# The first attention of a four-layer block rewritten: float32r score parts in two row halves, projections that come out transposed, two-bank PSUM slots

**Profiler page.** How to read it: one execution, slowest core, us unless ns; L and a number is a source line. 1 busy time by engine, 2 the same in 40 slices (tenths; PEclk the granted TensorE clock), 3 DMA queues, 4 the chain that set the end, 5 groups by cost and what they waited for, 6 DMA issues and landing times. The chain is left out here.

```text
span 1914.1 us, 27600 instructions
## 1 busy us (share of the span) xinstructions
PE 1539.5 (80%) x10060; PEld 901.4 (47%) x10060; DVE 1068.3 (56%) x1899; ACT 841.4 (44%) x1180; POOL 424.3 (22%) x376
## 2 busy tenths in 40 slices
PE   5888988898727999994889999999999973555444
PEld 3445544453626888883443544535545431222222
DVE  5666776664353344443544555445554525878873
ACT  3555555554203333331333435334343344667763
POOL 1111111120022232210220211202111011555543
PEclk9899999999757999998989999999999987778877
DMA  5111000000413564433210100001000031000000
GB/s 215 35 35 35 11 34 23 34 1 2 158 50 112 179 214 145 164 113 111 83 30 6 36 12 25 13 23 37 12 24 2 2 112 48 11 11 11 12 21 22
DMA packets 38289, 106.48 MB, mean 56 GB/s; under 512 B 4400, under 2 KB 14640, under 8 KB 34224
## 3 DMA queue, kind: packets, MB, share of 16 engines
q1 hardware_dynamic: 29696, 85.41, 12.4%
q0 software_dynamic: 5760, 18.88, 3.2%
q10 hardware_dynamic: 2736, 0.86, 0.2%
HBM read 81.28 MB, written 23.07 MB: 55 GB/s over the span
## 5 line engine op out<-in xcount | busy, mean ns | idle before, releaser
L508 DVE TENSOR_REDUCE w_neg_max<-ps 128x2 f32<-128x512 f32 x256 | 173.2, 689 | 113.8 <-PE ps L700 112.0
L608 ACT ACTIVATE w_probs<-ps 128x512 f32<-128x512 f32 (+1 forms) x256 | 131.8, 544 | 152.3 <-PE ps L720 152.3
L508 DVE TENSOR_REDUCE c_neg_max<-ps 128x2 f32<-128x512 f32 x256 | 165.1, 683 | 15.1 <-PE ps L689 14.3
L608 ACT ACTIVATE c_probs<-ps 128x512 f32<-128x512 f32 x256 | 131.0, 619 | 46.2 <-PE ps L717 45.9
L689 PE MATMUL ps<-c_kT,c_qT 96*128 96x256 bf16 x512 | 98.9, 285 | 20.8 <-DVE c_neg_max L508 13.7
L696 PE MATMUL ps<-w_kT,w_qT 99*64 99x256 bf16 x1024 | 106.2, 288 | 6.6 <-DVE w_neg_max L508 4.2
L1644 PE MATMUL ps<-f_w,f_xqT 128*128 128x512 bf16 x256 | 83.8, 500 | 32.3 <-DVE f_h L1519 23.3
L700 PE MATMUL ps<-w_mask_q,identb 128*128 128x512 bf16 x256 | 101.5, 396 | 0.0
L717 PE MATMUL ps<-w_qT,w_kT 102*128 102x512 bf16 (+1 forms) x256 | 90.8, 357 | 9.2 <-DVE w_neg_max L508 5.2
L717 PE MATMUL ps<-c_qT,c_kT 99*128 99x512 bf16 x256 | 85.2, 388 | 10.3 <-DVE c_neg_max L508 8.2
L720 PE MATMUL ps<-w_mask_k,identb 128*128 128x512 bf16 (+1 forms) x256 | 90.1, 354 | 0.0
(11 more groups left out here) (298 smaller groups left out, 3588.6 us busy)
## 6 DMA issues: line engine op xcount, KB each, us to landing
m_wgu<-in_m_wgu SPq DMA_DIRECT2D x8, 1408.0 KB, 6.2
y_d<-m_y SPq DMA_DIRECT2D x8, 1280.0 KB, 6.2
c_w_raw<-in_f_w SPq DMA_DIRECT2D x8, 1024.0 KB, 4.8
m_w_raw<-in_f_w SPq DMA_DIRECT2D x8, 1024.0 KB, 7.4
m_wd<-in_m_wd SPq DMA_DIRECT2D x8, 768.0 KB, 7.0
c_ctxT<-in_ctxT SPq DMA_DIRECT2D x8, 512.0 KB, 3.5
m_rows_d<-m_xn SPq DMA_DIRECT2D x8, 512.0 KB, 5.6
w_d<-m_w_int SPq DMA_DIRECT2D x8, 512.0 KB, 3.7
```

The lines of the kernel that those rows point to most:

```text
L508: nc.vector.tensor_reduce(neg_max[:, t, h:h + 2], bank(*j).rearrange("p (h k) -> p h k", h=2), AX.X, ALU.max, negate=True).then_inc(done[j ...
L608: nc.scalar.activation(weights(n), src, ACT.Exp).then_inc(done[jobs.slot(j)], 1)
```

**Old kernel.**

| What | us |
|---|---|
| median of three runs (1912.3 to 1917.28) | 1914.3 |
| the profiled execution | 1915.91 |
| its span in the profile | 1914.1 |
| PE / DVE / ACT / POOL busy in the span | 1539.5 / 1068.3 / 841.4 / 424.3 |
| row maxima of the first attention on DVE, 256 instructions | 165.1 |
| exponentials of the first attention on ACT, 256 instructions | 131.0 |

**Computes.**

```python
x = x + jnp.tanh(g_xattn[0]) * _L0_xattn_ref(_layernorm(x, axis=-1), ctx_2048, ctx_2048, ...)
x = x + jnp.tanh(g_ffn[0]) * _L0_ffn_ref(_layernorm(x, axis=-1), ...)
x = x + jnp.tanh(g_xattn[1]) * _L1_xattn_ref(_layernorm(x, axis=-1), ctx_2048, ...)
x = x + jnp.tanh(g_ffn[1]) * _L1_ffn_ref(_layernorm(x, axis=-1), ...)

def _L0_xattn_ref(q, k, v, Wq, Wk, Wv, Wfc, bfc):
    qh = (q @ Wq.T).reshape(N, S_, HEADS, HEAD_DIM).transpose(0, 2, 1, 3)
    kh = (k @ Wk.T).reshape(N, S_, GROUPS, HEAD_DIM).transpose(0, 2, 1, 3)
    vh = (v @ Wv.T).reshape(N, S_, GROUPS, HEAD_DIM).transpose(0, 2, 1, 3)
    kh = jnp.repeat(kh, GROUP_HEADS, axis=1)
    vh = jnp.repeat(vh, GROUP_HEADS, axis=1)
    score = jnp.einsum('bhqd,bhkd->bhqk', qh, kh) / math.sqrt(HEAD_DIM)
    attn = jax.nn.softmax(score, axis=-1)
    out = jnp.einsum('bhqk,bhkd->bhqd', attn, vh)
    out = out.transpose(0, 2, 1, 3).reshape(N, S_, EMBED)
    return out @ Wfc.T + bfc
```

**Modification.** The first attention gets a function of its own, `cross_attention`; the windowed attention keeps the old one. q is projected with the weights as the stationary operand, so that it comes out as features by tokens, for pairs of key/value heads; k likewise. ScalarE writes a float32r high part, VectorE the float32r rest, and twelve SBUF-to-SBUF transfers per batch put hi, hi, lo (q) and hi, lo, hi (k) of 16 features each into rows 0 to 47 and 64 to 111. A score matmul uses one of these row halves, and the two halves write different banks. Two rows instead of three hold the negated maxima. The PSUM slots are three of two banks each, so a reduction or an exponential covers 1024 columns of PSUM instead of 512. The copy of the attention output goes from VectorE to ScalarE, and projections and output steps stand in another order. The value product and the large projections remain float32.

```diff
-WORK, O_BANK = 6, 6
+WORK, O_BANK, SLOTS = 6, 6, 3
...
+def cross_attention(nc, own, sb, sem, io, ps, x, ident, identb, gates, neg_half, kept, work):
+
+    gate = gates[:, 0:1]
+    HI, LO, TOP = slice(0, 2 * HD), slice(2 * HD, 3 * HD), 3 * HD
+    ALL = TOP + 2
+    PAIRS_G, UNITS, RING, LAG = GROUPS // 2, 16, 6, 2
...
+    q_hi, q_lo = (sb("c_q_" + n, [P, PAIRS_G, SEQ], F32R) for n in ("hi", "lo"))
+    k_hi, k_lo = (sb("c_k_" + n, [P, SEQ], F32R) for n in ("hi", "lo"))
+    v_tok = [sb(f"c_v_tok{i}", [P, BT, GROUPS, SLOT]) for i in range(2)]
+    qT = [sb(f"c_qT{i}", [P, REP, PAIRS_G, SEQ], F32R) for i in range(2)]
+    kT = [sb(f"c_kT{i}", [P, PAIRS_G, SEQ], F32R) for i in range(2)]
...
+    def units(numbers):
+
+        out = []
+        for n in numbers:
+            out.append(("s", n, 0))
+            if n % 2 and n > LAG:
+                out.append(("pv", (n - LAG) // 2, 0))
+        return out
+
+    EARLY = 12
+    maxima = steps("p1", range(UNITS), 1)
+    late = units(range(EARLY, UNITS)) + steps("pv", [UNITS // 2 - 1], 0)
+    order = steps("norm", [0], 2) + merge(units(range(EARLY)), maxima, steps("norm", [1, 2], 2) + steps("xn", [0], 2)) \
+        + steps("mtr", [0], 1) + merge(late, steps("q", [0], 2) + steps("otr", [0], 0)[:0]) \
+        + steps("qspread", [0], 2) + steps("kv", [0], 2) + steps("otr", range(BT), 0) + steps("otr2", [0], 0) + steps("fc", [0], 0) \
+        + steps("wsum", [0], 2) + steps("stats", [0], 0)
+    jobs = Jobs(SLOTS, ("xn", "q", "kv", "p1", "mtr", "s", "otr", "otr2", "fc"), order, BATCH, [0] * SLOTS)
+    work.count[0:SLOTS] = jobs.total()
...
+    def banks(*job):
+        s = 2 * jobs.slot(job)
+        return ps[:, s:s + 2, :]
...
+                if what == "qspread":
+                    sp.wait_ge(q_lo_done, b + 1)
+                    j = ("s", UNITS - 1)
+                    if not (isinstance(b, int) and b < 2):
+                        sp.wait_ge(full[jobs.slot(j)], jobs.before(b - 2, j) + 1)
+                    for rt in range(2):
+                        rows = slice(64 * rt, 64 * rt + 64)
+                        for at, part in ((0, q_hi), (HD, q_hi), (2 * HD, q_lo)):
+                            at += 64 * rt
+                            sp.dma_start(qT[par][at:at + HD, :, :, :].bitcast(F32), part[rows, :, :].bitcast(F32)).then_inc(q_spread, 16)
+                if what == "kv":
+                    sp.wait_ge(k_lo_done, b + 1)
+                    for rt in range(2):
+                        rows = slice(64 * rt, 64 * rt + 64)
+                        for at, part in ((0, k_hi), (HD, k_lo), (2 * HD, k_hi)):
+                            at += 64 * rt
+                            sp.dma_start(kT[par][at:at + HD, :, :].bitcast(F32), part[rows, :].bitcast(F32)).then_inc(k_spread, 16)
...
+                if what == "q":
+                    j = ("q", n)
+                    dve.wait_ge(q_hi_done, b + 1)
+                    nc.vector.scalar_tensor_tensor(out=q_lo[:, :, :].rearrange("p g n -> p (g n)"),
+                                                   in0=banks(*j).rearrange("p a n -> p (a n)"), scalar=QSCALE,
+                                                   in1=q_hi[:, :, :].bitcast(F32).rearrange("p g n -> p (g n)"),
+                                                   op0=ALU.mult, op1=ALU.subtract).then_inc(q_lo_done, 1)
+                    dve.wait_ge(q_lo_done, b + 1)
+                    nc.vector.memset(settle[:, 1:2], 0.0).then_inc(done[jobs.slot(j)], 1)
...
+                if what == "p1":
+                    j = ("p1", n)
+                    t, gi, ip = p1_of(n)
+                    dve.wait_ge(full[jobs.slot(j)], jobs.before(b, j) + 1)
+                    nc.vector.tensor_reduce(neg_max[:, t, :, 2 * ip:2 * ip + 2, gi], banks(*j).rearrange("p r (i k) -> p r i k", i=2),
+                                            AX.X, ALU.max, negate=True).then_inc(done[jobs.slot(j)], 1)
...
+                if what == "q":
+                    j = ("q", n)
+                    act.wait_ge(full[jobs.slot(j)], jobs.before(b, j) + 1)
+                    act.wait_ge(q_spread, b * 96)
+                    nc.scalar.activation(q_hi[:, :, :].rearrange("p g n -> p (g n)"), banks(*j).rearrange("p a n -> p (a n)"),
+                                         ACT.Copy, scale=QSCALE).then_inc(q_hi_done, 1)
...
+                if what == "mtr":
+                    j = ("mtr", n)
+                    act.wait_ge(full[jobs.slot(j)], jobs.before(b, j) + 1)
+                    act.wait_ge(max_spread, b * 64)
+                    nc.scalar.activation(max_hi[:, :], banks(*j)[0:HEADS, 0, 0:SEQ], ACT.Copy).then_inc(max_hi_done, 1)
+                    act.wait_ge(max_hi_done, b + 1)
+                    for rt in range(2):
+                        row = 64 * rt + TOP
+                        act.dma_start(qT[par][row:row + 1, :, :, :].bitcast(F32), max_hi[16 * rt:16 * rt + 16, :].bitcast(F32)).then_inc(max_spread, 16)
+                    act.wait_ge(max_lo_done, b + 1)
+                    for rt in range(2):
+                        row = 64 * rt + TOP + 1
+                        act.dma_start(qT[par][row:row + 1, :, :, :].bitcast(F32), max_lo[16 * rt:16 * rt + 16, :].bitcast(F32)).then_inc(max_spread, 16)
+                if what == "s":
+                    j = ("s", n)
+                    act.wait_ge(full[jobs.slot(j)], jobs.before(b, j) + 1)
+                    nc.scalar.activation(probs[:, n % RING, :, :], banks(*j), ACT.Exp).then_inc(done[jobs.slot(j)], 1)
+                if what == "pv" and n % 2:
+                    at = n // 2
+                    act.wait_ge(pv_done, b * 4 + at + 1)
+                    nc.scalar.activation(oT[:, at // 2, at % 2, :], ps[:, O_BANK + at % 2, :], ACT.Copy).then_inc(o_done, 1)
...
+                    free(("q", n), outs=[("xn", n)])
+                    for gi in range(PAIRS_G):
+                        for k in range(KT):
+                            op = nc.tensor.matmul(banks("q", n)[:, gi // 2, gi % 2 * SEQ:gi % 2 * SEQ + SEQ], wq[:, k, gi, :],
+                                                  xnT[:, k, :], start=(k == 0), stop=(k == KT - 1))
...
+                    if n == 0:
+                        if isinstance(b, int) and b == 0:
+                            pe.wait_ge(padded, 4)
+                        pe.wait_ge(q_spread, b * 96 + 96)
+                        pe.wait_ge(k_spread, b * 96 + 96)
+                    free(("p1", n))
+                    for e in range(2):
+                        for rt in range(2):
+                            rows = slice(64 * rt, 64 * rt + TOP)
+                            op = nc.tensor.matmul(banks("p1", n)[:, rt, e * SEQ:e * SEQ + SEQ],
+                                                  qT[par][rows, 2 * ip + e, gi, t * P:t * P + P], kT[par][rows, gi, :],
+                                                  start=True, stop=True)
+                    op.then_inc(full[jobs.slot(("p1", n))], 1)
...
+                    half, ip, kb, go = unit_of(n)
+                    if n == 0:
+                        pe.wait_ge(max_spread, b * 64 + 64)
+                    free(("s", n))
+                    for rt in range(2):
+                        rows = slice(64 * rt, 64 * rt + ALL)
+                        op = nc.tensor.matmul(banks("s", n)[:, rt, :], kT[par][rows, 2 * half + go, kb * P:kb * P + P],
+                                              qT[par][rows, 2 * ip:2 * ip + 2, 2 * half + go, :], start=True, stop=True)
+                    op.then_inc(full[jobs.slot(("s", n))], 1)
...
-        layer(attention, work=work, windowed=False)
+        layer(cross_attention, work=work)
...
-        "c_wq": rows(L0_xattn_Wq.T),
-        "c_wkv": rows(np.concatenate([L0_xattn_Wk.T, L0_xattn_Wv.T], 1)),
+        "c_wq": q_pairs(L0_xattn_Wq.T),
+        "c_wk": k_pairs(L0_xattn_Wk.T),
+        "c_wv": rows(L0_xattn_Wv.T),
```

More of the change, by code:

```diff
@@ L1747, in out_heads, with q_pairs, k_pairs @@
         return w.reshape(HALVES, ROWS, REP, HD, -1).swapaxes(1, 2).reshape(w.shape)
+    def q_pairs(w):
+        return rows(w.reshape(-1, GROUPS // 2, 2, REP, HD).transpose(0, 1, 2, 4, 3).reshape(w.shape)).reshape(P, KT, GROUPS // 2, P)
+    def k_pairs(w):
+        return rows(w.reshape(-1, GROUPS // 2, 2, HD).transpose(0, 2, 3, 1).reshape(w.shape))
     def parts(a):
```

261 lines of the change are left out of this document (added).

**Forecast.** PE was taken to bound the first attention. Maxima stretch of 25 us plus tail of 26 made about 51 us a round, a gain of 1 to 2, plus a few us at the start: 1900 us, between 1855 and 1945.

**Effect.** New time over old: 1.0303, so slower.

The changed kernel takes 1972.28 us (median of four runs, 1971.7 to 1977.53), the kernel before 1915.79 us on the same chip: 56.5 us more, a ratio of 1.0303 with a 95% interval of 1.0278 to 1.0327. The prediction was 1900 us, between 1855 and 1945.

A forecast was written before the change was run, and what follows sets the result against it.

The forecast's parts named there:

- The serial order and the sum for the tail: Each round of the first attention: 25 us of maxima bound by DVE, then 26 us of PE tail, about 51 us.
- The output projection: In the tail of each round, on PE: stays float32 and costs 3.6 us as before.
- PE's work: First attention: without transposes of stacked parts and with two score matmuls sharing the array, PE falls to about 36 us a round.
- the rival that they don't: Scores of the first attention: float32r matmuls don't overlap; 5 us a round more would end at 1950 us; slower had 0.35.
- The transfers: Spread of about 1.5 MB of q and 0.4 MB of k per batch: should land behind the tail; 1 MB took 4.8 us.
- The rival for the other side: Transfers into 16-partition bands land slower, next maxima wait for k's: 5 us a round more, 1950 us; slower had 0.35.
- Wider slots: Maxima on DVE: half as many instructions of twice the width, about 19 us a round instead of 20.7.

**Why the prediction was wrong.**

The main cause of the measured 56.5 us is that the new order runs two halves of a round one after the other: 25 us of maxima, in which DVE sets the pace, and then a tail of 36 us, in which PE does late scores, q, k, v, the output transposes and the output projection (29 us busy) while DVE works for 5.5 us. With the order of the steps alone altered, so that seven of the sixteen maxima stood in the tail, the kernel took 1941.5 us, 30.8 less. That edit also moved four small transfers that ScalarE issued ahead of the late exponentials, behind which PE had waited 2.2 us for q in each round; how the 30.8 us divide between the two was not measured. Two further losses stand beside it. PE, left waiting between the pieces, fell to half clock: with the order kept and extra matmuls in the waits the kernel took 1952.56 us, 19.7 less. The transfers that spread q and k were waited for at the start: with four of the twelve the kernel took 1954.72 us, 17.6 less. All three edits together gave 1909.7 us, against 1916.82 of the kernel before on the same chip. (The runs with four transfers leave the low products out of the scores. With the other two edits, which leave nothing out, the kernel took 1923.93 us.)

- **The serial order and the sum for the tail, the step that failed.** The prediction saw the series and gave the stretch of the maxima 25 us; from 221.9 to 246.9 us the trace of the changed kernel shows just that. The mechanism was right, the size of the tail was not: 26 us predicted (its terms add up to 26.6 to 27.6), 36 measured. Beside the projection, told next, q, k and v took 12.8 us instead of 11 and the waits about 7 us instead of 4, while the output transposes took 3 instead of 4.
- **The output projection, the term that was mis-sized most.** It was put at 3.6 us a round. In 100 us of the trace before, the projection has 16 records and 7.1 us; they were read as two rounds, as the 64 reductions in the same 100 us suggested. A float32 matmul makes two records here, a round has 8 such matmuls, so the 16 records were one round, and the projection costs 7.1 us. At the lower clock it took 8.6. That is 5 us of the missing 10, 3.5 by the reading and 1.5 by the clock. The 100 us were not quite two rounds either: a round before was 56.2 us, not 50 to 53. That error went the other way: 51 us against 56.2 would have been a gain of 5 a round, and with 3.5 more for the projection still one of 1.7.
- **The clock, missing from the sum.** All terms were taken from a stretch with a granted clock near 1.00. The new order leaves PE waiting 2.2 us ahead of q, 1.8 and 1.1 us around the output transposes and 1.5 us behind the projection. Behind the wait ahead of q, behind those around the transposes and behind the last one, the granted clock is 0.5 to 0.6 for about 3, 3 and 7 us. q grew from 7.2 to 8.9 us and the projection from 7.1 to 8.6.
- **PE's work.** The prediction let it fall to 36 us a round. In 180 us PE is busy for 142.3 us after, 159.4 before, so 48.8 us in a round of 61.7 against 49.8 in one of 56.2. The transposes are gone, but the matmuls that stay run at a lower clock, and the row halves gave about half of what they can. Before, one 512-column score matmul or two 256-column maxima matmuls took 0.22 us from start to start, so 0.44 for the work of one step now. In the run with the altered order and extra matmuls, at full clock, a step behind a wait or behind the value product takes 0.33 or 0.34 us, but where steps are repeated one behind the other they take 0.23:

```profile
319.36 0.87 PE L1129 MATMUL ps<-c_kT,c_qT 48*128 48x256 f32 x12
320.06 1.55 PE L1147 MATMUL ps<-c_qT,c_kT 50*128 50x512 f32 x12
```

  The first row is three steps of four in 0.70 us, the second six pairs (0.39 of the 1.55 us are the length of the last matmul). So the float32r scores of the two halves do overlap, against the rival that they don't. The changed kernel's 16 score and 16 maxima steps seldom follow one another like this; an estimate at 0.33 us for each is a gain of about 3 us a round. What makes the other 0.1 us was not tested.
- **The transfers.** The prediction let them land behind the tail, and in the steady rounds they do. It priced them by a load of 1 MB in 4.8 us (about 9 us for a batch), where the 1,920 KB of a batch took 18.5 us, and it did not look at the first two batches, where the maxima follow the projections with no tail between: 17.2 and 17.0 us of waiting. The rival for the other side was that transfers into bands of 16 partitions land slower and the next maxima wait for k's in each round, 5 us a round and 1950 us in all (eight times 5 on 1900 are 1940). The batch landed later than priced, though 10 of the 18.5 us were the issue of twelve transfers and no run shows what the bands did; in the steady rounds nothing waited for it. The Trainium skill, "DMA: Bandwidth & Descriptors", section "Rules for kernel authors", asks for 128 partitions and 1 MiB or more in one transfer for the most bandwidth; these had 16 partitions on the receiving side and 256 KB (q) or 64 KB (k). No run here changed the shape alone.
- **Wider slots.** The prediction let maxima of twice the width take about 19 us a round instead of 20.7. That was right: 16 reductions of 1.22 us, 150.1 us in all against 165.1, or 1.9 us a round. But there are three slots instead of six, and in the tail q waits for one of them; no run changed the number of slots.

**What to carry to other kernels.**

Lay out a round in order of time and ask in each stretch which engine sets the pace; sums of busy time by engine say nothing when the busy stretches of two engines stand one behind the other. When a rewrite takes work off TensorE, look for the waits it leaves ahead of the large matmuls: they are paid twice, once as a wait and once as half clock. Look also at what an engine issues between two pieces of work that others wait for. And before a row is divided by rounds, count its records against the instructions of one round in the source.

**What the runs showed of the hardware that was not expected.**

- Two float32r matmuls of 512 columns with 50 rows, one in each row half, took 0.23 us together where pairs followed one another, hardly more than one bf16 matmul with 99 rows before (0.22 us). Behind a wait or another kind of matmul the pair took 0.33 us. A float32r weight load took 182 ns, the bf16 one 96 ns, but the two loads of a pair ran side by side, 0.19 us for both:

```profile
243.04 0.19 PEld L1138 LDWEIGHTS ps<-c_qT,c_kT 50*128 50x128 f32 x2
```

- ScalarE took 2.4 us to issue four transfers of 16 KB (248.05 to 250.50 us), and two exponentials, and through them PE, waited behind it. SyncE took 10 us to issue twelve.
